# A new order of work in blocks 0 to 2, and tanh and the first taps later in steady blocks of a small language model tower

**Profiler page.** One profiled execution on the slowest core, in us unless ns is written; L12 is line 12 of the kernel. 1 busy time (PEld: TensorE's weight loads), 2 busy tenths in 40 slices (PEclk: granted clock), 3 DMA queues, 4 the chain that ended last, 5 costly groups with the idle time before them and its releaser, 6 DMA issues.

```text
span 1295.8 us, 15928 instructions
## 1 busy us (share of the span) xinstructions
PE 1280.8 (99%) x5879; PEld 578.8 (45%) x5879; DVE 830.3 (64%) x920; ACT 603.4 (47%) x622; POOL 493.9 (38%) x500
## 2 busy tenths in 40 slices
PE   8999899999999999999999999999999999999998
PEld 3444344444444444444444444444444444444444
DVE  4887957667585666758666675866657586663321
ACT  3878254362725427272543727345272634527061
POOL 1132653435455244544524353452525444240100
PEclk9999999999999999999999999999999999999999
DMA  9733994949779495977949597694949869580200
GB/s 375 304 114 128 256 265 114 274 149 244 206 195 269 112 236 188 241 216 180 283 106 254 172 235 227 170 284 110 268 154 243 228 166 247 146 219 0 49 16 34
DMA packets 242414, 248.75 MB, mean 192 GB/s; under 512 B 190675, under 2 KB 190803, under 8 KB 240342
## 3 DMA queue, kind: packets, MB, share of 16 engines
q0 software_dynamic: 45440, 163.60, 41.1%
q1 hardware_dynamic: 196950, 84.85, 29.3%
HBM read 183.63 MB, written 19.67 MB: 157 GB/s over the span
## 4 chain that ended last, share of the span: by engine, by line
PE 89%; DMA 3%; DVE 3%; ACT 2%; issue 1%; POOL 1%; SPq 1%; DVEq 0%; ACTq 0%
PE py L1069 32%; PE pf L1051 32%; PE pm L1027 24%; DMA w1t<-in_L_attn_w_in_dram 1%; DMA h_t<-th 1%; PE pf L1087 1%; ACT a_t L603 1%; ACT act L612 1%; ACT a_t L608 0%; DVE zbuf L789 0%; DVE zbuf L764 0%; ACT h_t L568 0%; SPq L330 0%; DVE zbuf L769 0%; PE pm L989 0%
## 5 line engine op out<-in xcount | busy, mean ns | idle before, releaser
L1051 PE MATMUL pf<-xn_t,w1t 128*128 128x512 f16 x2048 | 444.8, 379 | 0.1
L1069 PE MATMUL py<-w2t,a_t 128*128 128x512 f16 x2048 | 444.6, 379 | 0.0
L1027 PE MATMUL pm<-wot,h_t 128*128 128x512 f16 x1536 | 336.5, 380 | 3.4 <-DVE h L810 3.4
L834 DVE TENSOR_TENSOR a_t<-act,a_t 128x1024 f16<-128x1024 f32 x128 | 156.3, 1224 | 238.2 <-ACT act L612 238.1
L1051 PEld LDWEIGHTS pf<-xn_t,w1t 128*128 128x128 f16 x2048 | 200.3, 98 | 242.0 <-ACT a_t L603 0.8
L1069 PEld LDWEIGHTS py<-w2t,a_t 128*128 128x128 f16 x2048 | 200.4, 98 | 241.6
L789 DVE TENSOR_TENSOR zbuf<-zbuf,tapbuf 128x1024 f32<-128x1024 f32 x168 | 205.5, 1223 | 70.6 <-DMA tapbuf<-tap_rows,ids 66.2
L400 POOL DMA_INDIRECT tapbuf<-tap_rows,ids x168 | 201.8, 1201 | 93.5 <-DVE zbuf L789 51.0
L1027 PEld LDWEIGHTS pm<-wot,h_t 128*128 128x128 f16 x1536 | 150.6, 98 | 185.9 <-DVE h L810 3.9
L586 ACT ACTIVATE th<-zbuf 128x1024 f32<-128x1024 f32 x56 | 59.0, 1053 | 247.8 <-DVE zbuf L789 138.3
L603 ACT ACTIVATE a_t<-pf 128x1024 int16<-128x1024 f32 x128 | 130.6, 1020 | 87.5 <-PE pf L1051 87.4
(11 more groups left out here) (123 smaller groups left out, 513.1 us busy)
## 6 DMA issues: line engine op xcount, KB each, us to landing
out_dram<-out_sb SPq DMA_DIRECT2D x64, 256.0 KB, 5.6
a_t<-in_L_ffn_W_dram SPq DMA_DIRECT2D x6, 1024.0 KB, 7.1
w1t<-in_L_attn_w_in_dram SPq DMA_DIRECT2D x4, 1024.0 KB, 16.4
tapbuf<-tap_rows,ids POOLq DMA_INDIRECT x168, 6.1
h<-in_L_attn_conv_w_dram SPq DMA_DIRECT2D x1, 2048.0 KB, 12.9
a_t<-in_L_attn_w_out_dram SPq DMA_DIRECT2D x2, 1024.0 KB, 24.4
tap_rows<-w2t SPq DMA_DIRECT2D x4, 512.0 KB, 12.1
xn_t<-act SPq DMA_TRANSPOSE x120, 4.2
```

Of the source, the lines that this page charges most:

```text
L834: nc.vector.tensor_tensor(a_t[:, 1, 2 * p:2 * p + 2, :], act32[:, p % 2, :, :], a_t[:, 0, 2 * p:2 * p + 2, :], ALU.subtract).then_inc(a_lo ...
L1027: mm = nc.tensor.matmul(pm[t % 2][:, :], h_t[:, s, k, t * P:(t + 1) * P], wot[:, w, k, :], start=(k == 0 and s == w), stop=(k == KI - 1 an ...
L1051: mm = nc.tensor.matmul(pf[p % 2][:, j, :], w1t[:, w, k, cols], xn_t[:, s, k, :], start=(k == 0 and w == s), stop=(k == KD - 1 and (w, s) ...
L1069: mm = nc.tensor.matmul(py[t % 2][:, :], a_t[:, s, k, tile], w2t[:, w, k, :], start=(k == 0 and s == w), stop=(k == KF - 1 and (s, w) == p ...
```

**Timings so far.**

- median of 3 runs: 1300.16 us (1297.6 to 1305.49)
- the profiled run's own time: 1297.6 us
- its span in the profile: 1295.8 us
- TensorE matmuls busy: 1280.8 us, 99% of the span
- VectorE busy: 830.3 us, 64%
- ScalarE busy: 603.4 us, 47%
- GpSimd busy: 493.9 us, 38%
- mean granted TensorE clock: 0.999

**Task.**

```python
h = rms_norm(rms_norm(emb_table[ids]) * norm_weight @ proj.T)          # 512 wide
# attn, on layernorm(h)
x_proj = layernorm(h) @ w_in.T                                         # 2048 wide
xi, gate = split(x_proj)
xc = causal_depthwise_conv(xi, conv_w, taps=4) + conv_b
h = h + (silu(xc) * D * silu(gate)) @ w_out.T
# ffn, on layernorm(h)
q = clip(round((layernorm(h) @ W1.T) / 0.1), -32768, 32767)
h = h + gelu(q * 0.1) @ W2.T                                           # 2048 wide inside
```

**Patch.** In blocks 0 and 1, VectorE takes the statistics of tile 0 ahead of a gate, and the low halves of two looked-up pairs ahead of the activations; ScalarE does the matching high halves ahead of the activations and `part_hi(9)` inside them. The taps of tiles 0 and 1 of block 2 are added at pairs 2 and 6 of block 0's activations, and tanh of block 2's tile 0 stands at pair 5. Block 1 gets a list of its own on VectorE and ScalarE (`first_conv_and_norm`), which begins with the statistics of tile 0, and its own order on GpSimd. TensorE does the small `low` matmul ahead of the last look-up and the last turn behind the load of the flag. In steady blocks `add_taps(m + 1, 0)` stands behind `h_lo(m, 3)` and the third `finish`, and `tanh(m + 1, 0)` moves from the end of the norm into the activations behind pair 3.

```diff
--- before.py
+++ after.py
@@ -462,25 +462,36 @@
             gather_z(2, 0)
             gather_z(2, 1)
             gather_taps(2, 1)
-            gather_taps(2, 2)
 
             for n in range(1, NB):
                 m = n + 1
                 conv = m < NB
                 more = m + 1 < NB
-                if conv:
+                if n == 1:
+                    layer_rstd(n, 0)
                     gather_gate(m, 1)
-                layer_rstd(n, 0)
-                if conv:
+                    layer_rstd(n, 1)
+                    gather_taps(m, 2)
                     gather_z(m, 2)
-                layer_rstd(n, 1)
-                if conv:
+                    layer_rstd(n, 2)
                     gather_gate(m, 2)
+                    layer_rstd(n, 3)
                     gather_z(m, 3)
-                layer_rstd(n, 2)
-                if conv:
                     gather_taps(m, 3)
-                layer_rstd(n, 3)
+                else:
+                    if conv:
+                        gather_gate(m, 1)
+                    layer_rstd(n, 0)
+                    if conv:
+                        gather_z(m, 2)
+                    layer_rstd(n, 1)
+                    if conv:
+                        gather_gate(m, 2)
+                        gather_z(m, 3)
+                    layer_rstd(n, 2)
+                    if conv:
+                        gather_taps(m, 3)
+                    layer_rstd(n, 3)
                 if conv:
                     gather_gate(m, 3)
                 if more:
@@ -652,16 +663,31 @@
             turned_hi(3)
             looked_tanh(1, 3)
             looked_hi(1, 0)
-            part_hi(9)
+            looked_hi(1, 1)
             for p in range(NP):
                 quantise(0, p)
                 gelu(0, p)
-                if p < 3:
+                if p == 0:
+                    part_hi(9)
+                elif p < 3:
                     looked_hi(1, p + 1)
-                elif p == 6:
+                elif p == 5:
                     tanh(2, 0)
 
-            def conv_and_norm(n, conv, more):
+            def first_conv_and_norm():
+                h_hi(2, 0)
+                tanh(2, 1)
+                xn_hi(1, 0)
+                h_hi(2, 1)
+                xn_hi(1, 1)
+                xn_hi(1, 2)
+                tanh(2, 2)
+                h_hi(2, 2)
+                xn_hi(1, 3)
+                tanh(2, 3)
+                h_hi(2, 3)
+
+            def conv_and_norm(n, conv):
                 m = n + 1
                 if conv:
                     h_hi(m, 0)
@@ -679,23 +705,23 @@
                 if conv:
                     tanh(m, 3)
                     h_hi(m, 3)
-                if more:
-                    tanh(m + 1, 0)
-
-            def activate(n):
+
+            def activate(n, more):
                 for p in range(NP):
                     quantise(n, p)
                     gelu(n, p)
-
-            conv_and_norm(1, True, True)
-            activate(1)
+                    if more and p == 3:
+                        tanh(n + 2, 0)
+
+            first_conv_and_norm()
+            activate(1, True)
             with act.Fori(0, NB - 4) as b:
-                conv_and_norm(b + 2, True, True)
-                activate(b + 2)
-            conv_and_norm(NB - 2, True, False)
-            activate(NB - 2)
-            conv_and_norm(NB - 1, False, False)
-            activate(NB - 1)
+                conv_and_norm(b + 2, True)
+                activate(b + 2, True)
+            conv_and_norm(NB - 2, True)
+            activate(NB - 2, False)
+            conv_and_norm(NB - 1, False)
+            activate(NB - 1, False)
 
         @block.vector
         def _(dve):
@@ -870,10 +896,10 @@
             looked_gate(1, 0)
             looked_silu(1, 1)
             part_lo(2)
+            layer_stats(0, 0, 0)
             looked_gate(1, 1)
-            layer_stats(0, 0, 0)
+            layer_norm(0, 0, 0)
             part_lo(3)
-            layer_norm(0, 0, 0)
             layer_stats(0, 0, 1)
             turned_lo(0)
             layer_norm(0, 0, 1)
@@ -894,21 +920,54 @@
             looked_gate(1, 2)
             turned_lo(3)
             looked_silu(1, 3)
+            looked_gate(1, 3)
+            looked_lo(1, 0)
+            looked_lo(1, 1)
             part_lo(7)
-            looked_gate(1, 3)
             for p in range(NP):
                 act_lo(0, p)
-                if p == 0:
-                    part_lo(8)
-                    looked_lo(1, 0)
-                elif p == 1:
-                    part_lo(9)
+                if p < 2:
+                    part_lo(8 + p)
+                elif p == 2:
+                    add_taps(2, 0)
                 elif p < 5:
                     looked_lo(1, p - 1)
-                elif p == 5:
-                    add_taps(2, 0)
-
-            add_taps(2, 1)
+                elif p == 6:
+                    add_taps(2, 1)
+
+            def first_conv_and_norm():
+
+                layer_stats(1, TT, 0)
+                silu(2, 0)
+                gate(2, 0)
+                layer_stats(1, TT, 1)
+                h_lo(2, 0)
+                silu(2, 1)
+                layer_norm(1, TT, 0)
+                layer_stats(1, TT, 2)
+                gate(2, 1)
+                layer_norm(1, TT, 1)
+                xn_lo(1, 0)
+                layer_stats(1, TT, 3)
+                h_lo(2, 1)
+                layer_norm(1, TT, 2)
+                xn_lo(1, 1)
+                finish(0, 0, 0)
+                add_taps(2, 2)
+                layer_norm(1, TT, 3)
+                xn_lo(1, 2)
+                silu(2, 2)
+                gate(2, 2)
+                finish(0, 0, 1)
+                h_lo(2, 2)
+                xn_lo(1, 3)
+                add_taps(2, 3)
+                silu(2, 3)
+                gate(2, 3)
+                h_lo(2, 3)
+                finish(0, 0, 2)
+                add_taps(3, 0)
+                finish(0, 0, 3)
 
             def conv_and_norm(n, slot_b, slot_n, conv, more):
                 b, m = n - 1, n + 1
@@ -947,11 +1006,10 @@
                 if conv:
                     silu(m, 3)
                     gate(m, 3)
+                    h_lo(m, 3)
+                finish(b, slot_b, 2)
                 if more:
                     add_taps(m + 1, 0)
-                if conv:
-                    h_lo(m, 3)
-                finish(b, slot_b, 2)
                 finish(b, slot_b, 3)
 
             def activations(n, more):
@@ -960,11 +1018,13 @@
                     if more and p == 1:
                         add_taps(n + 2, 1)
 
-            with dve.Fori(0, NB - 3) as b:
-                slot_b = dve.snap((b % 2) * TT)
-                slot_n = dve.snap(((b + 1) % 2) * TT)
-                conv_and_norm(b + 1, slot_b, slot_n, True, True)
-                activations(b + 1, True)
+            first_conv_and_norm()
+            activations(1, True)
+            with dve.Fori(0, NB - 4) as b:
+                slot_b = dve.snap(((b + 1) % 2) * TT)
+                slot_n = dve.snap((b % 2) * TT)
+                conv_and_norm(b + 2, slot_b, slot_n, True, True)
+                activations(b + 2, True)
             for n in (NB - 2, NB - 1):
                 conv_and_norm(n, (n - 1) % 2 * TT, n % 2 * TT, n < NB - 1, False)
                 activations(n, False)
@@ -1141,13 +1201,13 @@
             mix(0, 3)
             look_up_gate(1, 2)
             turn_xn(2)
-            look_up(1, 3)
             pe.wait_ge(low_squared, LOW_QUADS)
             pe.wait_ge(h1_done, TT - 1)
             nc.tensor.matmul(pm[0][0:1, 0:LOW_QUADS], ones[:, :], low_sq[:, :], start=True, stop=True).then_inc(low_reduced, 1)
-            turn_xn(3)
+            look_up(1, 3)
             pe.wait_ge(low_known, 1)
             no_low = pe.value_load(low_flag[0:1, 0:1], min_val=0, max_val=1)
+            turn_xn(3)
             look_up_gate(1, 3)
 
             def blocks(low):
```

**Effect.** Slower: a run takes 1.1% more time than it did.

The changed kernel takes 1315.71 us (median of 5 runs, 1309.08 to 1322.23), against 1300.16 us before: a ratio of 1.011, with a 95% interval of 1.0065 to 1.0155. The change makes the kernel slower by about 1%, and the prediction of 1294 us was 22 us too low. The profiled run took 1315.71 us, with a span of 1313.9 us against 1295.8.

What follows compares the result with a forecast made beforehand. The prediction took TensorE to bound the steady blocks, leaving only the time before block 2 to win. Its terms summed as 5.2 + 0.9 - 0.2 = 5.9 us, taking 1300.16 to about 1294 us, range 1288 to 1300.

Steps and rivals of the forecast that it cites:

- The step that failed: Steady blocks: TensorE runs back to back, so nothing moved there wins time; only what happens before block 2 can.
- The first term: Around block 1: removing TensorE's 3.38 us wait for h1 of tile 0 and 1.86 us of slow matmuls wins 5.2 us.
- The second term: Before block 1's mix wait: statistics swapped ahead of a gate shorten the 2.00 us first-normalised-tile wait; 0.9 us counted, at most 1.2.
- The third: Block 0: ScalarE's added part_hi after the first gelu makes pair 3's quantise end just when TensorE wants its bank; 0.2 us subtracted.
- The way to the other side: Steady blocks: VectorE or ScalarE, reordered, arrive 1 us late each time; 14 us over 14 blocks less 6 won, about 1308 us.

**Why the prediction was wrong.**

**The main cause.** GpSimd's new list of block 1 issues the three gathers of tile 2's taps (block 2) behind the rstd of tile 1: at 132.3 us, where 120.9 was possible. With these gathers alone put back ahead of the loop, the kernel took 1297.84 us in place of 1315.71, and so 17.9 us less, which is more than the whole slowdown of 15.6 us; the wait for the transposes of xn was gone. The late gathers leave the DMA engines idle from 120 to 130 us (share 0.00) and then run together with the transposes of block 1, which land 16.1 us after their issue instead of 5.1 before the change and 6.3 with the gathers put back. ScalarE waits 18.7 us for them to free its buffer, the last of them is issued late, and ffn_up waits 4.07 us for it.

The profiles split the gain like this: block 1 lost 14.1 us with the late gathers and 10.0 with them put back, the blocks behind it 12.8 and 1.5. So most of the gain came in later blocks, and a second loss of block 1 has another cause, which was not found: its ffn_up waits for ScalarE's quantise, which is held up by `act_lo`, and that by the wait for the next block's taps (with the gathers put back by one for an output store as well). These waits were 5.0 us in the changed kernel and 7.8 us with the gathers put back.

The Trainium skill, in "DMA: Bandwidth & Descriptors", section "Queues, rings and completion order", says that each of the DMA engines goes round between the queues that it has work for, a packet at a time. The traces agree in that transposes (issued by SyncE) and gathers (issued by GpSimd) slow each other, though they are issued by different engines: a transpose of xn lands in 16.1 us beside the crowded gathers and in 6.3 us with three of them moved out of the way.

**The step that failed.** The prediction said that only what happens before block 2 can win time, and then counted that stretch on VectorE, ScalarE and TensorE alone. GpSimd's list had no term at all, and neither had the DMA engines, though it is their work that this list places. The kernel before already had them at a share of 0.90 from 130 to 140 us and 1.01 from 133 to 146, with its three gathers begun at 128.1 us: there was little room to start them later and the transposes sooner. What the missing term measured is the 17.9 us above.

**The first term: right.** The prediction had 5.2 us for mix's wait for h1 of tile 0 in block 1 and the slow matmuls behind it. From the first ffn_up to the first ffn_down it was 53.6 us before and 48.4 us after, which is 5.2 us less.

**The second term: too small.** It had 0.9 us for the earlier first normalised tile, out of a wait of 2.00 us. The first ffn_up came 3.6 us sooner; 1.1 us of that is an earlier first mix (55.39 us instead of 56.49), which lies ahead of this edit, so about 2.5 us belongs to the new order. The wait went away as a whole. With the new order of block 0 alone the kernel took 1291.9 us, 7.4 below the kernel before; the prediction had 5.9 for the whole change.

**The third: nothing in place of 0.2 us.** It took off 0.2 us for a quantise made late in block 0. TensorE has no wait for ScalarE in block 0's ffn_up after the change; with block 0's order alone there is one of 0.4 us in the whole run.

**The way to the other side: the right sign, another mechanism.** It had VectorE or ScalarE reach every steady block 1 us late through their new order. With both steady moves put back (the next block's first taps ahead of h_lo, tanh at the end of the norm) the kernel still took 1319.16 us, so this was not what made it slower. Alone on the kernel before they cost 4.0 us (interval 1.2 to 9.6, from the ratio); the one profile of it (1300.98 us, below its median) has a single wait of 1.6 us in them, not 1 us in each block. I had read the absence of waits in the steady blocks as room. There was little of it: in block 3 before, the chain ran through 16.13 us of DMA transposes of h, and TensorE lost 0.2 us behind them.

**What stays open.** After the 17.9 us of the gathers, 1297.84 - 1291.9 = 5.9 us remain (5.2 us when each is taken against the runs of the kernel before beside it) for VectorE's and ScalarE's lists of block 1, the rest of GpSimd's new order there and the steady moves together; they were not told apart, and the 10.0 us that block 1 still loses are among them. The 12.8 us of the later blocks are not settled either: they went down to 1.5 us in the profile with the gathers put back, but also to 0.5 us behind block 2 in the profile with the steady moves put back, where blocks 1 and 2 lost 32.6 us instead and the time stayed. How a late block 1 is carried into later blocks isn't shown; the changed kernel runs blocks 2 and 3 without a loss before it waits in block 4.

**What to carry to other kernels.**

A list of DMA issues can be part of the critical path, even on an engine that is 38% busy: for each issue that moves, ask when its queue was idle, and what it will run beside at its new place. Do not put a gather whose buffer is free behind a wait on another engine's statistics. An order in which the main engine never waits may still have hardly any slack; where the chain of waits shows a DMA even once in a steady block, count the DMA engines' share in that window before moving anything near it.

**What the runs showed of the hardware.**

I had not expected that the engines move less while they are busier. From 145 to 155 us of the changed kernel, in two windows (the DMA share and GB/s are the last two columns), they are full:

```profile
145.00:150.00 5.00, 5.00 (x25) 2.28 (x24) 4.29 (x5) 1.21 (x2) 2.70 (x2) 1.00 1.14 134
150.00:155.00 5.00, 5.00 (x25) 2.29 (x24) 4.30 (x5) 1.53 (x2) 2.07 (x3) 1.00 1.27 183
```

and so they are with block 0's order alone:

```profile
145.00:150.00 5.00, 5.00 (x25) 2.25 (x24) 4.17 (x5) 1.06 (x1) 3.53 (x4) 1.00 1.13 292
150.00:155.00 5.00, 5.00 (x25) 2.27 (x24) 4.71 (x6) 0.63 (x1) 2.74 (x2) 1.00 1.05 315
```

At a share above 1 in both, the first moves 134 and 183 GB/s, the second 292 and 315. From 140 to 168 us it was 5.61 MB in 6833 packets against 7.96 MB in 10586. So the packets were not smaller (0.82 KB against 0.75 KB in the mean): each kept the engines busy for longer. Slow kernels are not alone in this, as the kernel before has 153 GB/s at a share of 1.03 from 145 to 150 us. Both mix gathers and transposes; why one mix moves so much less was not tried.

The scatter of a kernel can change with its order, too. The runs of the kernel before lie within 8 us; those with the steady moves alone lie within 18 us and those with the gathers put back within 17 us, each without the highest of its ten, with the same program and the same data each time. It is no measure of the time lost: with the next block's second taps summed at the end of the activations the kernel took 1329.15 us, the longest of all medians, and its four runs lie within 6 us. What sets the scatter was not tried.
